# Softmax-free attention block: denominators turned through DRAM instead of through TensorE

## What was changed

The denominators of a batch go to DRAM (8 rows), come back as 128 x 32, are turned into reciprocals there, go to DRAM again, and come back as 2 x 1 MB: four heads' rows, the same for each of 128 partitions, in slots of the ring that also holds weights. `q_norm` reads the ring in place of a PSUM bank. The transposes and spread matmuls are gone; the folds use four PSUM banks instead of two, one unit later; the normalisations of batch 0 are one unit later, those of batch 1 one stage later, and the last load of modulation weights is used two units earlier.

```diff
-MOD_STEPS = {2: 2, 8: 3, 10: 4, 15: 5}
+MOD_STEPS = {2: 2, 8: 3, 10: 4, 13: 5}
-FOLD_STEPS = {12: (0, 1), 13: (2, 3), 14: (4, 5), 15: (6, 7)}
-ITEMS = ["mod0", "mod1", "wq0", "mod2", "wq1", "mod3", "mod4", "fw0", "mod5", "fw1", "lb"]
+FOLD_STEPS = {13: (0, 1), 14: (2, 3), 15: (4, 5, 6, 7)}
+ITEMS = ["mod0", "mod1", "wq0", "mod2", "wq1", "mod3", "mod4", "mod5", "rb0", "rb1", "fw0", "fw1", "lb", "rb2", "rb3"]
...
+                elif name.startswith("rb"):
+                    sp.wait_ge(qn_ready, 4 * i + 4)
...
+                elif name.startswith("rb"):
+                    half = slice(4 * (i % 2), 4 * (i % 2) + 4)
+                    src = rscr[i // 2:i // 2 + 1, half, :].rearrange("b h s -> b (h s)").broadcast_to([P, SLOT])
...
+            def reciprocals(b):
+
+                sp.wait_ge(den_sb, b + 1)
+                for a in range(2):
+                    sp.dma_start(dscr[b, 4 * a:4 * a + 4, :], hn[a::32, 0, :]).then_inc(den_out[b], 16)
+                sp.wait_ge(den_out[b], 32)
+                sp.dma_start(rcol[:, :], dscr[b].rearrange("h (q c) -> (h q) c", q=P // HEADS)).then_inc(den_in[b], 16)
+                sp.wait_ge(r_ready, b + 1)
+                sp.dma_start(rscr[b].rearrange("h (q c) -> (h q) c", q=P // HEADS), rcol[:, :]).then_inc(r_out[b], 16)
+                sp.wait_ge(r_out[b], 16)
+
             for name in ITEMS[5:]:
+                if name in ("rb0", "rb2"):
+                    reciprocals(int(name[-1]) // 2)
                 load(name)
...
# GpSimd: splits of the odd heads of batch 1
-                for n in {1: (9,), 2: (11, 13), 3: (15,)}.get(s, ()):
+                for n in {2: (9, 11), 3: (13, 15)}.get(s, ()):
                     q_lo(n - 1)
                     q_split(n)
...
# ScalarE
-                if 11 <= u < 15:
-                    q_hi(2 * (u - 11))
+                if 12 <= u:
+                    q_hi(2 * (u - 12))
...
-                if s in (2, 3):
-                    q_hi(4 * s)
-                    q_hi(4 * s + 2)
                 if s >= 1:
                     ln2_tile(s - 1)
...
                 if s >= 2:
                     route_exp(s - 2)
+                if s in (2, 3):
+                    q_hi(4 * s)
+                    q_hi(4 * s + 2)
...
# VectorE
+                dve.wait_ge(den_in[b], 16)
+                dve.tensor_scalar(rcol[:, :], rcol[:, :], EPS_DEN, None, ALU.add).then_inc(den_eps, 1)
+                dve.wait_ge(den_eps, b + 1)
+                dve.reciprocal(rcol[:, :], rcol[:, :]).then_inc(r_ready, 1)
...
             def q_norm(n):
                 b, h = divmod(n, HEADS)
-                dve.wait_ge(bc_done, n + 1)
-                dve.tensor_tensor(sig[b][:, h, :], sig[b][:, h, :], bc_bank(n)[:, :], ALU.mult).then_inc(qn_ready, 1)
+                if h % 4 == 0:
+                    landed(dve, f"rb{n // 4}")
+                r = ring[:, slot(f"rb{n // 4}"), :].rearrange("p (h s) -> p h s", h=4)[:, h % 4, :]
+                dve.tensor_tensor(sig[b][:, h, :], sig[b][:, h, :], r, ALU.mult).then_inc(qn_ready, 1)
...
-                if u == 9:
+                if u == 11:
                     recip(0)
-                if 11 <= u < 15:
-                    q_norm(2 * (u - 11))
-                    q_norm(2 * (u - 11) + 1)
                 if 12 <= u:
-                    q_lo(2 * (u - 12))
+                    q_norm(2 * (u - 12))
+                    q_norm(2 * (u - 12) + 1)
+                if 13 <= u:
+                    q_lo(2 * (u - 13))
                 sig_q(u)
...
-                for n in {1: (8, 9, 10), 2: (11, 12, 13)}.get(s, ()):
+                for n in {2: range(8, 12), 3: range(12, 16)}.get(s, ()):
                     q_norm(n)
                 if s >= 2:
                     route_max(s - 2)
-                if s == 2:
-                    q_norm(14)
-                    q_norm(15)
...
# TensorE: den_transpose, r_transpose and spread go, with all their calls
-                if h >= 2:
-                    pe.wait_ge(mwl_ready, h - 1)
-                pe.matmul(ps_t[h % 2][:, :], mT[:, h, :], wosum[:, h, :], start=True,
+                if h >= 4:
+                    pe.wait_ge(mwl_ready, h - 3)
+                pe.matmul(ps_fold[h % 4][:, :], mT[:, h, :], wosum[:, h, :], start=True,
```

More of the change, by code:

```diff
@@ L48 @@
 MODS = [("sa", 0), ("ca", 1), ("ga", 2), ("sb", 3), ("cb", 4), ("gb", 5)]
-MOD_STEPS = {2: 2, 8: 3, 10: 4, 15: 5}
+MOD_STEPS = {2: 2, 8: 3, 10: 4, 13: 5}
 LN1_STEPS = {5: (4, 5), 6: (6, 7)}
-FOLD_STEPS = {12: (0, 1), 13: (2, 3), 14: (4, 5), 15: (6, 7)}
-ITEMS = ["mod0", "mod1", "wq0", "mod2", "wq1", "mod3", "mod4", "fw0", "mod5", "fw1", "lb"]
+FOLD_STEPS = {13: (0, 1), 14: (2, 3), 15: (4, 5, 6, 7)}
+ITEMS = ["mod0", "mod1", "wq0", "mod2", "wq1", "mod3", "mod4", "mod5", "rb0", "rb1", "fw0", "fw1", "lb", "rb2", "rb3"]
 def build(nc, x_d, c_d, wmod_d, wq_d, bq_d, z_d, wo_d, m_d, fw_d, lb_d, bb_d, rb_d, map_d, out_d):
     with ExitStack() as ctx:
+        dscr = nc.dram_tensor("dscr", (B, HEADS, S), F32, kind="Internal").ap()
+        rscr = nc.dram_tensor("rscr", (B, HEADS, S), F32, kind="Internal").ap()
         def sb(name, shape, dt=F32):
@@ L88, in build @@
         mrow = sb("mrow", [P, HID])
-        rden_hi = sb("rden_hi", [P, TPB, 4, 2], F32R)
+        rcol = sb("rcol", [P, HEADS * S // P])
         et = sb("et", [P, 2, S])
         brow = sb("brow", [P, FW], F32R)
[L92 to L95, removed]
+        picks = sb("picks", [P, B + 1], F32R)
+        pick_g = picks[:, 0:B]
+        pick_b = picks[:, B:B + 1]
         msk = sb("msk", [P, 8])
@@ L112, in build @@
         wt = sb("wt", [P, E, NR])
-        rden = wt[:, :, :].rearrange("p e r -> p (e r)")[:, 0:TPB * HEADS] \
-            .rearrange("p (c j a) -> p c j a", c=TPB, j=4)
         hw = rfull[:, 0:ER]
@@ L139, in build @@
         ps_den = bank[2]
-        ps_bc = [bank[3], bank[4]]
         ps_t = [bank[5], bank[6]]
+        ps_fold = bank[3:7]
         ps_h = bank[3:7]
@@ L161, in ffn_et @@
             return 0 if t == TILES - 2 else 1
[L163 to L166, removed]
         x_in = [sem(f"x_in{t}") for t in range(TILES)]
@@ L185, in build @@
         q_done, neg_ready, e_ready, bq_ready, sig_ready = sem("q_done"), sem("neg_ready"), sem("e_ready"), sem("bq_ready"), sem("sig_ready")
-        den_done, den_sb, denT_done = sem("den_done"), sem("den_sb"), sem("denT_done")
-        rfull_zero, r_ready, rT_done, rrow_ready = sem("rfull_zero"), sem("r_ready"), sem("rT_done"), sem("rrow_ready")
-        bc_done, qn_ready, qh_act, qh_pool = sem("bc_done"), sem("qn_ready"), sem("qh_act"), sem("qh_pool")
+        den_done, den_sb = sem("den_done"), sem("den_sb")
+        den_out, den_in, r_out = ([sem(f"{w}{b}") for b in range(B)] for w in ("den_out", "den_in", "r_out"))
+        den_eps, r_ready = sem("den_eps"), sem("r_ready")
+        qn_ready, qh_act, qh_pool = sem("qn_ready"), sem("qh_act"), sem("qh_pool")
         ql_ready, ql_pool = sem("ql_ready"), sem("ql_pool")
@@ L392, in mod_evac @@
                 if i == 5:
-                    act.wait_ge(bc_done, HEADS)
+                    act.wait_ge(gate_done, B)
                 act.activation(mod_row(i), mod_bank(i), ACT.Copy).then_inc(mrow_ready, 1)
@@ L414, in ln2_apply @@
                 if t == 0:
-                    act.wait_ge(denT_done, B)
+                    act.wait_ge(den_out[1], 32)
                 act.wait_ge(t_done, TILES + t - 1)
@@ L458, in den_rows @@
                 act.activation(hn[:, 0, :], ps_den[:, :], ACT.Copy).then_inc(den_sb, 1)
[L460 to L463, removed]
             def mw_hi(h):
                 act.wait_ge(mw_done, h + 1)
-                act.activation(MW[0][:, h, :], ps_t[h % 2][:, :], ACT.Copy).then_inc(mwh_ready, 1)
+                act.activation(MW[0][:, h, :], ps_fold[h % 4][:, :], ACT.Copy).then_inc(mwh_ready, 1)
             def hw_hi(t):
@@ L495, in _ @@
                     mw_hi(h)
-                if u == 10:
-                    r_rows(0)
                 exp_q(u)
@@ L506, in _ @@
             for s in range(TILES):
-                if s in (0, 1):
-                    (den_rows, r_rows)[s](1)
-                if s in (2, 3):
-                    q_hi(4 * s)
-                    q_hi(4 * s + 2)
+                if s == 0:
+                    den_rows(1)
                 if s >= 1:
@@ L637, in mw_lo @@
                 dve.wait_ge(mwh_ready, h + 1)
-                dve.tensor_tensor(MW[1][:, h, :], ps_t[h % 2][:, :], MW[0][:, h, :].bitcast(F32), ALU.subtract).then_inc(mwl_ready, 1)
+                dve.tensor_tensor(MW[1][:, h, :], ps_fold[h % 4][:, :], MW[0][:, h, :].bitcast(F32), ALU.subtract).then_inc(mwl_ready, 1)
             for t in range(TPB):
@@ L647, in _ @@
             idq = ident[:, :].rearrange("p (j i) -> p j i", j=4)
-            for a in range(2):
-                step(dve.tensor_tensor(pick[:, 4 * a:4 * a + 4], idq[:, :, a], idq[:, :, a + 2], ALU.add))
```

(27 more changed lines are left out.)

## The computation

```python
mod = silu(c) @ wmod                        # sa, ca, ga, sb, cb, gb
h = layernorm(x) * (1 + ca) + sa
sig_q = elu(h @ Wq.T + bq) + 1              # per batch, head: 512 x 128
num = einsum('bshd,hde->bshe', sig_q, M)
den = einsum('bshd,hd->bsh', sig_q, z) + 1e-6
x = x + ga * (repeat(num / den, 4 heads) @ Wo.T)
h = layernorm(x) * (1 + cb) + sb
x = x + gb * (base_W h + base_b + lora(h, router weights))
```

## The kernel as it stood

| | |
|---|---|
| time, median of 3 runs | 186.53 us |
| profiled execution, its own time / span of its trace | 187.41 / 185.4 us |
| busy: TensorE, VectorE, GpSimd, ScalarE | 92%, 64%, 44%, 39% |
| TensorE, 103 to 126 us | 23.00 of 23.00 us busy |
| TensorE waits for the row of batch 1 (ScalarE), for q_norm of batch 0 | 1.6 us, 0.6 us |
| DMA engines, 45 to 60 / 60 to 73 / 73 to 86 us, busy share | 1.03 / 0.83 / 0.01 |
| denominators of batch 0 copied to SBUF (ScalarE, starts 52.29, 0.60) | 52.9 us |
| first q_norm of batch 0 (VectorE) | 63.98 us |
| GpSimd splits the FFN weights | 85.4 to 97.2 us |

### Profiler output for the unedited kernel

How to read it: one execution, slowest core, us unless ns; L and a number is a source line. 1 busy time by engine, 2 the same in 40 slices (tenths; PEclk the granted TensorE clock), 3 DMA queues, 4 the chain that set the end, 5 groups by cost and what they waited for, 6 DMA issues and landing times.

```text
span 185.4 us, 2475 instructions
## 1 busy us (share of the span) xinstructions
PE 171.0 (92%) x868; PEld 130.9 (71%) x868; DVE 119.6 (64%) x283; ACT 73.0 (39%) x146; POOL 81.5 (44%) x102
## 2 busy tenths in 40 slices
PE   6777969999999899999997999999999999999890
PEld 3244638887566666546675789898988989899780
DVE  3572987569662668736697386396865555666673
ACT  3014663439925535474102663342423306044410
POOL 7308999601110182445992269819330312223023
PEclk9969999999999999999999999999999999999999
DMA  5999999999999991000110000000101010100004
GB/s 134 350 369 417 410 424 419 288 216 207 214 286 224 240 251 43 4 0 0 11 46 0 0 4 0 0 2 0 60 0 57 0 57 4 57 0 22 37 0 170
DMA packets 6299, 23.27 MB, mean 125 GB/s; under 512 B 1296, under 2 KB 1296, under 8 KB 4368
## 3 DMA queue, kind: packets, MB, share of 16 engines
q1 hardware_dynamic: 5296, 16.83, 24.1%
q0 software_dynamic: 992, 6.30, 16.8%
HBM read 21.03 MB, written 2.10 MB: 125 GB/s over the span
## 4 chain that ended last, share of the span: by engine, by line
PE 72%; DVE 14%; DMA 4%; issue 3%; ACT 3%; SPq 1%; POOL 1%; ACTq 0%; DVEq 0%
PE bank L886 20%; PE bank L959 19%; PE bank L984 4%; PE bank L985 4%; PE bank L983 4%; DMA ring<-wmod_dram 4%; PE bank L938 4%; PE bank L829 3%; PE bank L1003 3%; PE bank L860 2%; PE bank L926 2%; DVE HT L561 2%; PE bank L871 2%; PE bank L901 2%; DVE gates L604 1%
## 5 line engine op out<-in xcount | busy, mean ns | idle before, releaser
L886 PE MATMUL bank<-HT,WQ 128*128 128x512 f32 x192 | 48.6, 400 | 2.7 <-ACT HT L398 1.2
L886 PEld LDWEIGHTS bank<-HT,WQ 128*128 128x128 f32 x192 | 35.0, 188 | 15.4 <-issue 4.8
L398 ACT ACTIVATE hfull<-bank,mods 128x128 f32<-128x128 f32 (+1 forms) x38 | 16.7, 507 | 28.7 <-PE bank L871 27.8
L959 PE MATMUL bank<-MW_hi,ql 128*128 128x512 f32 x64 | 25.0, 391 | 0.0
L611 DVE SCALAR_TENSOR_TENSOR sig<-bank,bqs,et 128x512 f32<-128x512 f32 x16 | 12.0, 748 | 17.1 <-ACT et L445 17.1
L443 ACT ACTIVATE et<-bank,bqs 128x512 f32<-128x512 f32 x16 | 11.0, 684 | 27.3 <-PE bank L886 24.6
L985 PE MATMUL bank<-WQ,HT 128*128 128x328 f32 x64 | 20.0, 312 | 0.0
L983 PE MATMUL bank<-WQ,HT 128*128 128x328 f32 x64 | 20.0, 312 | 0.0
L289 POOL TENSOR_SCALAR rs<-mv 128x1 f32<-128x1 f32 (+1 forms) x10 | 3.0, 299 | 32.4 <-DVE mv L549 32.2
L368 POOL TENSOR_TENSOR x_sb<-et,x_sb 128x512 f32<-128x512 f32 x7 | 9.0, 1292 | 18.0 <-DVE et L773 17.9
L561 DVE TENSOR_TENSOR HT<-hfull,HT 128x512 fp32r<-128x512 f32 x16 | 12.6, 801 | 5.9 <-ACT HT L432 4.6
(11 more groups left out here) (142 smaller groups left out, 343.5 us busy)
## 6 DMA issues: line engine op xcount, KB each, us to landing
ring<-wmod_dram SPq DMA_DIRECT2D x6, 1024.0 KB, 9.0
wosum<-wo_dram POOLq DMA_DIRECT2D x6, 1024.0 KB, 11.6
x_sb<-x_dram SPq DMA_DIRECT2D x8, 256.0 KB, 7.4
wosum<-wo_dram SPq DMA_DIRECT2D x2, 1024.0 KB, 11.9
out_dram<-x_sb SPq DMA_DIRECT2D x8, 256.0 KB, 2.0
ring<-fw_dram SPq DMA_DIRECT2D x2, 655.0 KB, 9.7
ring<-wq_dram SPq DMA_DIRECT2D x2, 512.0 KB, 10.9
ring<-wq_dram SPq DMA_DIRECT2D x1, 1024.0 KB, 8.4
```

The costliest lines, as they stand in the source:

```text
L398: return act.activation(dst, src, ACT.Identity, bias=mods[:, 2 * layer, k, b:b + 1], scale=mods[:, 2 * layer + 1, k, b:b + 1])
L886: ins = pe.matmul(ps_main[u % 2][:, :], WQ[:, w, h, k, :], HT[:, b, half, k, :], start=(half == 0 and k == 0 and w == 0), stop=(half == 1 ...
L959: ins = pe.matmul(ps_main[t % 2][:, :], lhs, MW[w][:, h, :], start=(h == 0 and a == 0 and w == 0), stop=(h == HEADS - 1 and a == 1))
```

## Forecast, written ahead of the run

TensorE was taken to bound the kernel where the change acts, busy from 103 to 126 us. From 186.5 us, gains of 0.9 and 1.2 and a 5.1 us stall gave 189.5 us, range 185.5 to 193.5.

## Timing with the edit

Change in run time: +4.9%.

The changed kernel takes 196.39 us (194.91 to 196.71, 4 runs) beside 186.74 us before (186.36 to 187.34): ratio 1.0486, 95% interval 1.0439 to 1.0534. It is slower, as forecast, but by 9.65 us where 3.0 were forecast, and outside the range. The profiled execution took 196.6 us, its span is 193.9 us (before 187.41 and 185.4).

The account below looks back on a forecast made before the run.

Parts of the forecast that it names:

- 16 spread matmuls and four groups of transposes leave TensorE: TensorE, gapless from 103 to 126 us: removing them saves 3.8 + 1.8 us, with two waits at most about 7.8 us.
- five spreads: Spread matmuls on TensorE behind the first layer norm 2 transposes: their removal was to gain 1.2 us.
- The rows of batch 0 land near 74 us: Batch 0's first repeated rows, after four dependent transfers beside full DMA engines; the first normalisation ran at 64.0 before.
- layer norm 2 starts near 102.4: First layer norm 2 transposes, behind GpSimd's weight block ending near 100.3: 102.4 instead of 103.3 us, 0.9 us gain left.
- Projection 4 stalls about 5.1 us: Batch 1: normalisations move to stage 3, GpSimd's splits come late, and TensorE's projection 4 stalls about 5.1 us.
- its own terms: After projection 3: GpSimd splits until 14.4 us; projection 4 starts at 5.2, needs the last two heads at 8.0 + 1.4.
- The sum: Whole kernel: 186.5 - 0.9 - 1.2 + 5.1 = 189.5 us.
- The way to the other side: Rows land near 69 us, splits overlap better, stall 2 us: about 181.5 us; chance of faster 0.19.

## Review

### Why the prediction was right in direction and wrong in size

**The main cause of the measured outcome** is the schedule of batch 1 that came with the change: the splits of its heads in high and low parts run a stage later on ScalarE and GpSimd. GpSimd needs 6.4 us for four heads and ends the last at 136.6 us, while TensorE begins projection 4 (the projection of the first tile of batch 1), which needs them, at 126.4 us. TensorE waits 4.4 us there and runs at half clock behind the wait; the stage takes 12.85 us instead of 5.5. This is 7.35 of the 8.5 us by which the traced span grew. With only this schedule put back, and the way through DRAM kept, the kernel took 189.8 us instead of 196.4 (ratio to the kernel before 1.012 instead of 1.049). With only VectorE's normalisations put back it took 195.1: the place of the splits is what costs.

**The second cause** is the trip of batch 0's denominators through DRAM at a time when the DMA engines are busy with weights. Four dependent transfers took 4.1, 6.05, 4.25 and 4.6 us; VectorE stood 8.0 us before the first normalisation, and GpSimd's split of the FFN weights and layer norm 2 ran behind it. Beside the kernel before, the trip shows as a gain that stayed away: layer norm 2 started at 102.84 us, hardly before the old 103.17, behind a wait of 3.3 us on TensorE, and the next projection ran partly at half clock. Without that trip (the loads took other data) layer norm 2 started at 97.6 us and the kernel took 190.2 us (ratio 1.017). The two causes add: with both taken away it took 183.2 us, 1.8% less than the kernel before. Put back alone, the schedule saves 3.67% and the trip 3.18%, with intervals that overlap: that the schedule weighs more is read from the trace, and the times alone do not settle it.

Point by point:

- *16 spread matmuls and four groups of transposes leave TensorE, at most about 7.8 us with their waits.* Not contradicted as a ceiling. Where five spreads stood between two fixed points, 1.2 us came back, as forecast. With both losses away the gain is 1.8%, some 3.4 us. In that kernel's trace TensorE still waited 2.6 us ahead of layer norm 2, and the projection behind it took 1.1 us longer than at full clock; this is most of the 4.4 us that are missing.
- *The rows of batch 0 land near 74 us, layer norm 2 starts near 102.4.* Nearly right, in part by luck: the rows landed at 72.65, 1.35 us earlier, and what hangs behind them took 1.8 us longer, so that layer norm 2 started at 102.84 (before 103.17). The gain up to there was 0.3 us where 0.9 were forecast. The Trainium skill (DMA: Bandwidth & Descriptors, Queues, rings and completion order) says that each engine takes its queues in turn and empties a whole packet of one before the next; the 16 KB that took 6.05 us beside the big loads and 1.7 us without them are in line with this.
- *Projection 4 stalls about 5.1 us* (its own terms give 5.0). The mechanism was right, and the trace shows the wait. The size was not: the stage lost 7.35 us. The splits ended 15.4 us after projection 3 instead of 14.4. Ahead of them GpSimd's three small layer norm operations took 2.9 us, and another 1.8 us went by until ScalarE had its part of the split ready. With only VectorE's normalisations put back the same three operations took 1.5 us, and the splits ended 14.0 us after projection 3; why these operations were slower with the change stays open. And the last six matmuls ran at half clock, 2.76 us instead of about 1.4.
- *The step that failed* is that a wait costs TensorE its own length and nothing more. After 3.3 us of idleness the granted clock fell to 1.2 GHz, and the stretch of projection 2 took 2.6 us longer than before; the same happened in projection 4. The sum had no term for it. With matmuls that nobody reads put in the waits, the stretch of projection 2 came back from 8.56 to 5.98 us, and the whole kernel from a ratio of 1.049 to 1.033 (193.9 us).
- The terms that were missed are 0.6 us (start of layer norm 2), 2.6 (clock, projection 2), 1.4 (clock, projection 4) and 1.0 (splits later): 5.6 us, against the 5.5 that the span exceeds the sum by (8.5 - 3.0). Of the other 1.15 of the measured 9.65 us, 0.7 lie outside the traced spans, and the rest is the difference between the traced executions and the medians.
- *The way to the other side, rows landing near 69 us and a stall of only 2 us:* neither came. Even with nothing to wait for in batch 0 TensorE waited 4.4 us for the splits.

### What to carry to other kernels

When work is moved later on one engine, add up what the engines behind it still have to do before the fixed point that needs it; here GpSimd, which got no new work and only had its 6.4 us of splits for four heads moved by a stage, decided, and not VectorE, whose work was rewritten. A small transfer is priced by what else the DMA engines do at that moment: three small ones and a load of 1 MB, each behind the one before, cost 19 us beside weight loads. And a wait of TensorE is to be priced with the slow stretch that may follow it: here 3.3 us of idleness were followed by 2.6 us more.

### What the runs showed of the hardware that was not expected

- After TensorE had been idle for 3.3 us it ran at 1.2 GHz for about 5.6 us although it was busy all that time; after 4.2 us idle, 12 matmuls took about 0.43 us each from one to the next instead of 0.23. The 1.6 us wait of the kernel before was followed by no fall. After 2.6 us it went both ways: with the round trip of batch 0 left out, projection 2 took 5.50 us; with the schedule of batch 1 put back it took 7.10 us, with only the normalisations put back 7.08 us, and with both causes away 6.64 us, each behind a wait of 2.57 us.
- The length of the trip varied from execution to execution: the load of 16 KB as 128 x 32 took 6.05, 7.20, 8.41 and 8.48 us in four traces of kernels that are the same up to there. This and the clock, which went both ways behind the same wait, are likely reasons for the wider spread of the changed kernels' times (187.7 to 193.7 us with the schedule of batch 1 put back), but no run isolates either.
- A load of 1 MB that gives every partition the same 8 KB landed in 5.6 us median, no slower than loads of different rows (8.4 us for the modulation weights, at busier times).
